# Three early loads through a spare room, and a guarded extra turn of TensorE's loop

## The edit

Units 6, 7 and 8 are loaded into three places of a new tile, without a wait for a slot; GpSimd waits for each load and for the slot, and copies the unit (128 x 2048 float32) into it. TensorE's loop turns 17 times. In the last turn it does the products of unit 62, the transposes of a unit 64 that does not exist (slot 0's old data, released by a semaphore that ScalarE raises behind its last copy; nobody reads the result), and the products of unit 63; everything behind that stands in an `If` on the turn. The code of two units of products behind the loop is gone.

```
--- before.py
+++ after.py
@@ -46,6 +46,10 @@
     TURNS = GROUPS // BG
 
 
+    EARLY = range(6, 9)
+
+
+
     PBODY = XS
     AHEAD = 2
     PTURNS = UNITS // PBODY
@@ -90,6 +94,7 @@
             return ctx.enter_context(nc.semaphore(name))
 
         x_sb = sb("x_sb", [P, XS, FPP * D])
+        spare = sb("spare", [P, len(EARLY), FPP * D])
         xt_sb = sb("xt_sb", [P, XTS, UB * F])
         gram_sb = sb("gram_sb", [P, 2, J, BLK])
         square = sb("square", [P, QS, SQ])
@@ -103,6 +108,7 @@
         zeroed = sem("zeroed")
         padded = sem("padded")
         loaded = [sem(f"loaded{s}") for s in range(XS)]
+        loaded_early = [sem(f"loaded_early{s}") for s in range(len(EARLY))]
         begun = sem("begun")
         transposed = sem("transposed")
 
@@ -160,6 +166,11 @@
             nc.gpsimd.affine_select(out=ident[:, :], in_=ident[:, :], compare_op=ALU.not_equal, fill=1.0,
                                     base=0, pattern=[[-1, P]], channel_multiplier=1).then_inc(ident_ready, 1)
 
+            for n, k in enumerate(EARLY):
+                pool.wait_ge(loaded_early[n], 16)
+                pool.wait_ge(transposed, 2 * STEPS * (k - XS + 1))
+                nc.gpsimd.tensor_copy(x_sb[:, k % XS, :], spare[:, n, :]).then_inc(loaded[k % XS], 16)
+
             pool.wait_ge(padded, 1)
             for n in range(GROUPS - 1):
                 pool.wait_ge(swapped, n + 1)
@@ -177,6 +188,10 @@
         def _(sp):
             for n in range(GROUPS):
                 for k in range(GU):
+                    if n * GU + k in EARLY:
+                        e = EARLY.index(n * GU + k)
+                        sp.dma_start(spare[:, e, :], x_units[n, k]).then_inc(loaded_early[e], 16)
+                        continue
                     if n * GU + k >= XS:
                         sp.wait_ge(transposed, 2 * STEPS * (n * GU + k - XS + 1))
                     sp.dma_start(x_sb[:, k % XS, :], x_units[n, k]).then_inc(loaded[k % XS], 16)
@@ -231,14 +246,16 @@
                                                         xt_sb[:, k % XTS, c + i0:c + F], start=True, stop=True)
                     last.then_inc(grams, 1)
 
-            with pe.Fori(0, PTURNS) as turn:
-                for k in range(PBODY):
-                    gram_unit(turn, k - AHEAD)
-                    if k == 0:
-                        pe.wait_ge(ident_ready, 1)
-                    transpose_unit(turn, k)
-            for k in range(PBODY - AHEAD, PBODY):
-                gram_unit(PTURNS - 1, k)
+            with pe.Fori(0, PTURNS + 1) as turn:
+                gram_unit(turn, -2)
+                pe.wait_ge(ident_ready, 1)
+                transpose_unit(turn, 0)
+                gram_unit(turn, -1)
+                with pe.If(turn < PTURNS):
+                    for k in range(1, PBODY):
+                        transpose_unit(turn, k)
+                        if k < PBODY - 1:
+                            gram_unit(turn, k - 1)
 
         @block.scalar
         def _(act):
@@ -253,6 +270,9 @@
                             act.wait_ge(grams, PARTS * (u - XTS + 1 + AHEAD))
                         src = xt_ps[:, n, half, :, :].rearrange("d t (c q) -> d q c t", q=Q)
                         nc.scalar.copy(dst[:, n, half, :, :, :], src).then_inc(moved, 1)
+                if u == UNITS - 1:
+
+                    act.sem_inc(loaded[0], 16)
                 if u % GU == GU - 1 and u // GU in STORE_AT:
                     m = STORE_AT.index(u // GU)
                     act.wait_ge(packed, (m + 1) * NP)
```

## The computation

```
def reference(x):                       # x: float32 [2048, 64, 128]
    gram = einsum('bfd,bgd->bfg', x, x)        # 64 x 64 products of each batch
    return gram[:, IU, JU]                    # the 2016 pairs above the diagonal, IU, JU = triu_indices(64, k=1)
```

## Baseline

| | before |
|---|---|
| time, median of 3 runs | 224.99 us (224.33 to 225.85) |
| profiled execution | 224.9 us, its span 223.0 us |
| TensorE matmuls busy | 186.0 us (83%) |
| VectorE, ScalarE, GpSimd busy | 127.4, 136.3, 121.4 us |
| DMA moved | 83.82 MB, mean 376 GB/s |
| 60 to 100 us | TensorE busy 40.00 us, DMA 419 GB/s |
| 100 to 150 us | TensorE busy 47.02 us of 50, DMA 406 GB/s |
| 150 to 190 us | TensorE busy 33.26 us of 40, DMA 403 GB/s |
| TensorE's transposes idle before them | 13.4 us until a load of x_sb, 15.8 us "issue" |
| instruction queues q8, q14 | 7 packets, 0.11 MB; 9 packets, 0.07 MB |
| GpSimd's packing copies | 509, mean 302 ns |

### Profiler output for the unedited kernel

How to read it: one execution, slowest core, us unless ns; L and a number is a source line. 1 busy time by engine, 2 the same in 40 slices (tenths; PEclk the granted TensorE clock), 3 DMA queues, 4 the chain that set the end, 5 groups by cost and what they waited for, 6 DMA issues and landing times. The chain is left out here.

```text
span 223.0 us, 22801 instructions
## 1 busy us (share of the span) xinstructions
PE 186.0 (83%) x10496; PEld 177.1 (79%) x10496; DVE 127.4 (57%) x157; ACT 136.3 (61%) x271; POOL 121.4 (54%) x515
## 2 busy tenths in 40 slices
PE   4639999999999999999999799979696996959200
PEld 4528899998999999998999799979695995959200
DVE  6001366666567676666676567664749265483182
ACT  0533377777777777777777677757575674737051
POOL 1000008585857676858576856767491926729041
PEclk9985799999999999999999999999999999999755
DMA  6992699999999999999999999999999999999935
GB/s 228 420 413 79 215 378 373 385 389 386 426 425 413 407 428 422 422 419 423 408 386 407 426 388 389 406 423 424 424 391 401 403 377 418 362 367 422 420 148 192
DMA packets 11968, 83.82 MB, mean 376 GB/s; under 512 B 1328, under 2 KB 1712, under 8 KB 3760
## 3 DMA queue, kind: packets, MB, share of 16 engines
q1 hardware_dynamic: 10512, 74.13, 83.1%
q10 hardware_dynamic: 1440, 9.50, 10.7%
HBM read 67.11 MB, written 16.52 MB: 375 GB/s over the span
## 5 line engine op out<-in xcount | busy, mean ns | idle before, releaser
L154 POOL COPY rows<-square 128x78 f32<-128x78 f32 (+32 forms) x509 | 120.7, 302 | 96.6 <-DVE square L292 95.8
L255 ACT COPY xt_sb<-xt_ps 128x512 f32<-128x512 f32 x256 | 131.5, 600 | 68.0 <-PE xt_ps L212 68.0
L229 PE MATMUL gram_ps<-xt_sb 128*32 128x64 f32 (+1 forms) x8448 | 113.5, 212 | 11.9 <-issue 9.6
L229 PEld LDWEIGHTS gram_ps<-xt_sb 128*32 128x32 f32 x8448 | 105.6, 113 | 16.9 <-issue 12.3
L286 DVE COPY gram_sb<-gram_ps 128x384 f32<-128x384 f32 x128 | 68.5, 550 | 87.9 <-PE gram_ps L229 83.8
L212 PE MATMUL xt_ps<-ident,x_sb 64*128 64x64 f32 x2048 | 79.7, 228 | 14.4 <-DMA x_sb<-x 13.4
L212 PEld LDWEIGHTS xt_ps<-ident,x_sb 64*128 64x128 f32 x2048 | 71.5, 141 | 18.2 <-issue 15.4
L292 DVE STREAM_TRANSPOSE square<-gram_sb 128x3072 f32<-128x3072 f32 (+2 forms) x17 | 54.1, 3188 | 1.7
L154 ACT COPY rows<-square 128x32 f32<-128x32 f32 (+13 forms) x14 | 3.5, 258 | 8.8 <-issue 8.4
L277 DVE MEMSET xt_sb<- 128x1024 f32 x4 | 3.6, 912 | 1.5 <-PEq L326 1.0
L255 ACT ACT_TABLE_LOAD x1 | 1.3, 1283 | 5.1 <-PE gram_ps L229 5.1
## 6 DMA issues: line engine op xcount, KB each, us to landing
x_sb<-x SPq DMA_DIRECT2D x64, 1024.0 KB, 8.2
out<-rows ACTq DMA_DIRECT2D x9, 1008.0 KB, 9.8
out<-rows SPq DMA_DIRECT2D x6, 1008.0 KB, 17.9
out<-rows SPq DMA_DIRECT2D x1, 370.5 KB, 2.7
out<-rows SPq DMA_DIRECT2D x1, 248.0 KB, 3.1
out<-rows ACTq DMA_DIRECT2D x1, 207.0 KB, 2.6
out<-rows SPq DMA_DIRECT2D x1, 182.5 KB, 3.3
```

What stands on the lines that cost most here:

```text
L154: copy(dst, src).then_inc(done, 1)
L229: last = nc.tensor.matmul(products(n)[q * BLK:(q + 1) * BLK, j0:j0 + F - i0, m], xt_sb[:, k % XTS, c + i0:c + i0 + HF], xt_sb[:, k % XTS, ...
L255: nc.scalar.copy(dst[:, n, half, :, :, :], src).then_inc(moved, 1)
```

## Forecast, written ahead of the run

It took TensorE as fully busy from 25 us, the DMA as the limit after 100 us, and the last products as setting the end. 225.0 - 3.6 (end) - 2.5 (lead) + 2.0 (code) + 0.3 (branches) = 221.2 us, range 217.8 to 224.0.

## Timing with the edit

Change in run time: +1.7%.

The changed kernel took 229.65 us (median of 4 runs, 228.62 to 230.42) against 225.41 us for the kernel before, run beside it: a ratio of 1.0174 with a 95% interval of 1.0123 to 1.0226. It is slower. The profiled execution took 228.62 us, with a span of 226.8 us (before 223.0).

What follows compares the result with a forecast made beforehand.

Steps and rivals of the forecast that it cites:

- Step 1: Kernel's end: the 4.02 us stall before the last products goes, moving last swap, packing and stores 3.6 us earlier.
- Step 2: Kernel's start: early loads in the DMA gap of 15 to 30 us clear backlog, worth an estimated 2.5 us after 100 us.
- Step 3: TensorE's first pass: code waits behind loads, 3.88 us at 16.11; the next two fetches meet three more loads; 2 us charged.
- Small terms: GpSimd's copies, below 5 us each, just fit before unit 8 is needed; branches in the loop cost 0.3 us.
- The way to be slower that the prediction priced at 229.2 us: First pass: two further stalls of 3.88 us, no gain from the lead: 225.0 + 7.8 - 3.6.

## Review

### Why the prediction was wrong

The prediction was 221.2 us, within 217.8 to 224.0, with 0.08 for slower by over 1%. The kernel took 229.65 us, 1.7% more than before.

**The main cause.** The three early loads went into the DMA queues while TensorE's loop code was still being fetched, the code came up to 3.4 us later, and by unit 5 TensorE was 4.4 us late. With the early loads alone the kernel took 230.06 us, 2.2% more than before; with the whole change, but those three loads held back until TensorE had its code, 225.91 us, a ratio of 1.0011. Nothing else differs between the latter and the changed kernel. The path is: two waits for code of 2.34 and 1.94 us instead of 0.36 and 0.29 (3.6 us more together), a unit of products at the 1.2 GHz level behind them (2.78 us instead of 1.64), so that unit 5's transposes start at 34.65 us instead of 30.21 and unit 9's load, which waits for them, is issued at 35.90 us. The DMA, with its early loads done, moved 23 GB/s from 25 to 30 us where it had moved 215, and by 40 us it was 1.7 MB or 4.0 us behind. Nothing later gives it back: the kernel before has TensorE fully busy from 60 to 100 us, and behind that still for 47.0 of 50 us, with the DMA at 406 GB/s; TensorE is still 3.7 us late at the last unit, unit 63. The new loop brings the last products back to their old time, but not the stores queued in the DMA, which end the kernel.

That the waits are for code, the trace shows: each ends 1.2 to 1.6 us after a packet of 16 KB in TensorE's instruction queue q8 is through. In the kernel before the last two such packets of the first turn start at 17.79 and 21.49 us, with the early loads at 19.54 and 24.94, and with these loads held back at 17.58 and 21.72. The waits stand at the same places in the code wherever they show (behind 57, 21, 18 or 19, and 113 matmuls or transposes of a unit), and never again once the loop has turned once. The Trainium skill, Runtime: NRT & Kernel Launch, section Instruction fetch mechanics, says that an engine's code comes by its own DMA queue in blocks of 256 instructions; the trace agrees, with 124 to 126 pairs of a matmul and its weight load from wait to wait, one packet of queue q8 for each. The page calls the cost mostly hidden; the waits with the DMA full were 1.4 to 3.9 us a block in the kernels before and after.

**Step 1, the end of the kernel.** The prediction had the stall of 4.02 us before the last products go, the end come 3.6 us sooner, and nothing take that back. The mechanism was right up to the last product. With the new loop alone the stall was gone, the last products ended at 209.0 us instead of 212.3 (208.7 was forecast), and the packing came 3.2 us sooner. But the time did not move: 225.33 us, ratio 0.9999. The prediction took the queued stores to be drained by 213 us. Most of the 16 DMA engines were done by 215 us; one was not. In the kernel before 40 GB/s still flow from 214.5 to 217.5 us, at a mean share of 0.11, with two DMA packets under way at a time and later one, and the 4 us stall let the late engine catch up. Without the stall the last store waits behind it: 6.9 us to land instead of 3.3. Leaving 1 MB of stores out shows it: 1.1% faster with the new loop (0.9891, interval 0.9847 to 0.9935), nothing in the kernel before (1.0015, interval 0.9974 to 1.0056). So two chains ended almost together, and only one of them was shortened.

**Step 2, the lead of the early loads, "worth an estimated 2.5 us".** No run shows any gain from it. It would have needed unit 9's load to be issued well before the kernel before had made up the three loads. That load waits for unit 5's transposes, which end at 31.4 us in the kernel before, and by 33 us both kernels had moved the same, 290 and 288 GB/s on average. The prediction named this wait and then did not read its time off the timeline. Held back until TensorE had its code, the early loads did no harm and brought nothing either (225.91 us against 225.33 with the loop alone), though unit 6's load, the first of them, then went out later than before, at 24.2 us instead of 21.2. Early and without the delayed code they were never run; that they would gain nothing then is argued from the 31.4 us, not measured.

**Step 3, the wait for code: "I charge 2 us".** Right in kind, the size was off: 4.4 us in the changed kernel, and about 5 with the early loads alone. The two later blocks of code had come soon, 4.2 and 3.7 us after the one before, because the DMA was nearly idle then, in the very gap that the change set out to fill; with the three loads queued it was 5.8 and 5.4 us. The length of a wait is a poor measure of this, since it depends on TensorE's own speed too: with the loop alone, in the same idle gap, the two waits were 0.70 and 1.67 us instead of 0.36 and 0.29, the second of them because TensorE did the 113 products ahead of it in 1.49 us instead of 2.55, and the last block came at 23.7 us instead of 24.0. The way to be slower that the prediction priced at 229.2 us and gave little weight is near the 229.65 us measured, but by luck: the two stalls grew by 3.6 us and not by 7.8, a slow clock behind them cost 1.1, and the gain of 3.6 us at the end, which it took off, did not come.

**Small terms.** GpSimd's copies took 1.90 us each, below the bound of 5 us, and delayed nothing that counts. Their bound was read off a mean over packing copies of all sizes (302 ns) as if it were that of 126 columns, which did no harm. The guard's branch took 77 ns in most turns, 1.3 us over 17 turns and not 0.3, but with the loop alone no cost of it shows in the time, and units still follow each other about 2.8 us apart in the first turns with the loop alone, as before.

**The sum by the runs:** the early loads alone cost 2.2% (ratio 1.0217), the loop alone nothing (0.9999), both together 1.7% (1.0174). The intervals of the first and the last overlap, so no gain of the loop beside the early loads is shown. Of the 8.4 us between forecast and measurement, 3.6 are the gain at the end that did not come, 2.5 the lead that did not, and about 2.4 the delay of TensorE beyond the 2 us charged. The stall that the loop removes is no gain here, because behind it one DMA engine's backlog ends at the same time.

**What stays open.** Where a packet of code waits while loads are queued; the trace shows only that it starts later. How much the late engine costs in the changed kernel itself: leaving a store out there gave 228.21 us with a scatter of 2.5%, from which nothing follows. And why one of the 16 DMA engines is behind at the end; no run was made on it. The Trainium skill, DMA: Bandwidth & Descriptors, section Latency and other measured facts, says that engines 7 and 15 are usually slower than the others in traces, and holds this to be specific to transfers whose descriptors are made in software. The profile lists all data transfers here as "hardware_dynamic" and doesn't tell the engines apart, so no run here shows whether it is one of them.

### What to carry to other kernels

A gap in the DMA's work during the first pass over a long loop is not free room: the engine's code comes by DMA too, and loads put there delay it (here by 3.4 us at the last block). Before transfers are moved ahead, find the first transfer that is not moved and read when its wait ends: if that time stays, the lead is lost there. And at the end of a kernel, a trickle of a sixteenth of the DMA's rate is a second chain, which becomes the end when the first is cut; look for it behind the last computation as well as before.

### What the runs showed of the hardware

- In TensorE's first turn a block of its code (16 KB, about 125 matmuls with their weight loads) took 0.9 to 1.3 us to transfer with the DMA idle or full. The blocks started 3.7 to 4.6 us apart where little else was queued, and 5.1 to 6.7 us apart behind queued loads (all eight kernels). TensorE went on 1.2 to 1.6 us after the block it waited for was through.
- A loop of 1,280 matmuls and weight loads was not fetched again at its turns: 5 packets for 17 turns, 7 with 256 pairs of straight code behind it. The first 217 pairs waited for no packet.
- At the end of 84 MB one DMA engine was some 4 us behind the other 15: 25 to 27 GB/s at a share of 0.07 with a single packet in flight (the changed kernel and the one with the loop alone, where 363 GB/s flowed just before).
- GpSimd copied 128 x 2048 float32 within SBUF in 1.90 us.
